# Two expert layers around an attention layer: the experts' products dealt in another order on TensorE, and their gathers dealt anew on GpSimd

## What was changed

In both expert layers TensorE no longer turns the next expert's rows between an expert's two products, but after the second one. The turn of expert 1's rows and its first product go ahead of the index set of expert 7, the last. Of the 32 gathers, two more follow the scatters of expert 0 (4 where there were 2); 2 follow those of expert 1 (3 before), 3 those of expert 2 (3), 3 those of expert 3 (3), 2 those of expert 4 (3) and 2 those of expert 5 (2). The work itself is the same.

```diff
--- before.py
+++ after.py
@@ -279,7 +279,7 @@
         H_B, O_B, RANK_B = (4, 5), (6, 7), (6, 7)
 
         INDEXED = 4
-        GATHERED = (16, 18, 21, 24, 27, 30, 32, 32, 32)
+        GATHERED = (16, 20, 22, 25, 28, 30, 32, 32, 32)
 
         def out_bank(e, h):
             return psum[:, O_B[h] if e else TR[h], :]
@@ -1037,17 +1037,19 @@
                 for e in range(E):
                     if e + 1 < E:
                         passed_of(e + 1)
+                    if e == E - 1:
+                        turn_rows(1)
+                        first_half(1)
                     index_of(e)
                     if e == INDEXED:
                         turn_rows(0)
                         first_half(0)
                     if e == INDEXED + 1:
                         second_half(0)
-                turn_rows(1)
                 for e in range(1, E):
-                    first_half(e)
-                    if e + 1 < E:
-                        turn_rows(e + 1)
+                    if e > 1:
+                        turn_rows(e)
+                        first_half(e)
                     second_half(e)
 
             def attention():
@@ -1419,15 +1421,16 @@
                 for e in range(E):
                     if e + 1 < E:
                         passed_of(e + 1)
+                    if e == E - 1:
+                        rows_in(1)
                     index_of(e)
                     if e == INDEXED:
                         rows_in(0)
                     if e == INDEXED + 1:
                         scale(0)
-                rows_in(1)
                 for e in range(1, E):
-                    if e + 1 < E:
-                        rows_in(e + 1)
+                    if e > 1:
+                        rows_in(e)
                     scale(e)
 
             def attention():
```

## The computation

```python
x = x + 0.5 * _L0_ffn_ref(_layernorm(x), gate_w, ln_w, ln_b, fc1s, b1s, fc2s, b2s)
x = x + _L0_attn_ref(_layernorm(x), Wq, Wk, Wv, Wo, pek, pev)
x = x + 0.5 * _L0_ffn_ref(_layernorm(x), gate_w, ln_w, ln_b, fc1s, b1s, fc2s, b2s)

def _L0_ffn_ref(x, ...):                      # 8 experts, each takes k = 512 of 4096 tokens
    scores = softmax(xf @ gate_w.T)
    vals, idx = top_k(scores.T, k)            # each expert picks its tokens
    y = xf[idx]                               # gather
    y = (y - mean) * rsqrt(var + 1e-5) * ln_w + ln_b
    h = gelu(y @ fc1s[e].T + b1s[e])          # 128 -> 512, the first product
    out = (h @ fc2s[e].T + b2s[e]) * vals     # 512 -> 128, the second product
    xf = xf.at[idx].add(out)                  # scatter-add
```

## The kernel as it stood

| what | value |
|---|---|
| time before, median of 3 runs | 836.47 us (831.04 to 838.86) |
| the profiled execution's own time, and its span | 837.61 us, 835.9 us |
| TensorE matmul busy | 626.4 us (75%) |
| VectorE busy | 477.6 us (57%) |
| ScalarE busy | 268.3 us (32%) |
| GpSimd busy | 263.7 us (32%) |
| chain that ended last, by engine | PE 50%, DVE 18%, POOL 14%, issue 8%, DMA 6% |

### Profiler output for the unedited kernel

One profiled execution on the slowest core, in us unless ns is written; L12 is line 12 of the kernel. 1 busy time (PEld: TensorE's weight loads), 2 busy tenths in 40 slices (PEclk: granted clock), 3 DMA queues, 4 the chain that ended last, 5 costly groups with the idle time before them and its releaser, 6 DMA issues.

```text
span 835.9 us, 24611 instructions
## 1 busy us (share of the span) xinstructions
PE 626.4 (75%) x10720; PEld 481.2 (58%) x10720; DVE 477.6 (57%) x1556; ACT 268.3 (32%) x390; POOL 263.7 (32%) x300
## 2 busy tenths in 40 slices
PE   6456996461755799899988999999878555998461
PEld 2233563350433688798877978889766233555331
DVE  7786231127731668686867676778769887322110
ACT  3651222141532233333332433333321472122120
POOL 2346768643444000000000000005130017768653
PEclk9655799785775579999999999999997755789786
DMA  8434223226398837466756455475352606223222
GB/s 213 131 109 121 49 33 43 32 24 160 115 229 244 131 48 118 66 108 78 110 75 99 81 97 83 88 99 125 83 116 68 201 21 183 62 33 39 36 26 20
DMA packets 104606, 79.32 MB, mean 95 GB/s; under 512 B 25753, under 2 KB 97586, under 8 KB 104370
## 3 DMA queue, kind: packets, MB, share of 16 engines
q1 hardware_dynamic: 91042, 62.78, 36.3%
q0 software_dynamic: 13440, 14.95, 10.8%
q10 hardware_dynamic: 16, 0.00, 0.0%
HBM read 50.64 MB, written 27.01 MB: 93 GB/s over the span
## 4 chain that ended last, share of the span: by engine, by line
PE 50%; DVE 18%; POOL 14%; issue 8%; DMA 6%; ACT 2%; SPq 1%; DVEq 0%; POOLq 0%; ACTq 0%
PE banks L1101 12%; PE banks L1168 7%; PE banks L1158 6%; PE banks L1127 6%; PE banks L1104 5%; POOL out_dram L604 5%; POOL x_mid L604 5%; DVE arena L1335 5%; PE banks L1030 3%; PE banks L1018 3%; DMA key_parts<-arena 3%; POOL arena L592 2%; DMA arena<-table,arena 2%; DVE arena L1483 2%; PE banks L1119 2%
## 5 line engine op out<-in xcount | busy, mean ns | idle before, releaser
L837 ACT ACTIVATE arena<-banks 128x1024 f32<-128x1024 f32 x96 | 101.5, 1057 | 194.8 <-PE banks L1127 194.8
L1483 DVE TRANSPOSE_TENSOR_REDUCE arena<-banks 128x32 f32<-128x1024 f32 x96 | 120.0, 1250 | 44.2 <-PE banks L1104 37.5
L1101 PE MATMUL banks<-arena 128*128 128x32 bf16 x3072 | 127.6, 194 | 12.5 <-DMA arena<-key_parts 5.1
L1101 PEld LDWEIGHTS banks<-arena 128*128 128x128 bf16 x3072 | 107.0, 101 | 35.3 <-issue 31.5
L770 ACT ACTIVATE arena<-banks,arena 128x512 f32<-128x512 f32 x64 | 44.0, 687 | 185.9 <-PE banks L1018 185.9
L652 POOL COPY arena<-arena 128x576 f32<-128x576 f32 x8 | 5.3, 666 | 286.3 <-PE banks L1158 283.4
L1104 PE MATMUL banks<-arena 96*128 96x64 bf16 x1536 | 81.4, 197 | 0.8 <-issue 0.8
L1030 PE MATMUL banks<-arena 128*128 128x128 f32 x512 | 70.6, 304 | 3.6 <-ACT arena L770 3.6
L1030 PEld LDWEIGHTS banks<-arena 128*128 128x128 f32 x512 | 68.7, 219 | 6.7 <-ACT arena L770 6.7
L592 POOL DMA_INDIRECT arena<-table,arena x64 | 62.0, 970 | 30.8 <-issue 18.9
L1018 PE MATMUL banks<-arena 128*128 128x512 f32 x128 | 68.8, 677 | 3.6 <-DVE arena L1416 3.6
(11 more groups left out here) (200 smaller groups left out, 927.7 us busy)
## 6 DMA issues: line engine op xcount, KB each, us to landing
query_parts<-arena SPq DMA_DIRECT2D x8, 768.0 KB, 5.4
arena<-query_parts SPq DMA_DIRECT2D x16, 384.0 KB
table<-arena SPq DMA_DIRECT2D x2, 2176.0 KB, 9.6
arena<-in_L_ffn_fc2s_dram SPq DMA_DIRECT2D x4, 1024.0 KB, 9.9
arena<-query_parts SPq DMA_DIRECT2D x16, 256.0 KB
arena<-query_parts SPq DMA_DIRECT2D x32, 128.0 KB
key_parts<-arena SPq DMA_DIRECT2D x8, 384.0 KB, 6.4
arena<-query_parts SPq DMA_DIRECT2D x16, 192.0 KB
```

What stands on the lines that cost most here:

```text
L837: nc.scalar.activation(dst, psum[:, 2 * r:2 * r + 2, :].rearrange("p u (h n) -> p u h n", h=H), ACT.Exp, scale=HD ** -0.5).then_inc(s_prob, 1)
L1101: pe.matmul(sc[:, :, 2 * a:2 * a + 2], rel_k[:, y:y + P], q_st[:, r, :, q0 + 2 * a:q0 + 2 * a + 2], start=(a == 0), stop=False, skip_group ...
L1483: step(v.tensor_reduce(mp, psum[:, 2 * (s % 3):2 * (s % 3) + 2, :].rearrange("p u (h n) -> p (u h) n", n=32), AX.X, ALU.max, apply_transpo ...
```

## Timing with the edit

The kernel now needs 2.7% less time.

The changed kernel takes 817.25 us (median, 809.27 to 817.87) against 837.62 us before: a ratio of 0.9729, 95% interval 0.9677 to 0.9782, so 2.7% faster. The profiled execution has a span of 815.2 us, 20.7 us shorter than before (835.9 us).

What follows compares the result with a forecast made beforehand. GpSimd's stream of gathers and scatters was taken as the bound in an expert layer. Net gains of 11.8 and 11.1 us, 22.9 us off 836.5 us, gave 813.6 us; with 1 us allowed at expert 2, 814.5 us, range 808 to 823.

Steps and rivals of the forecast that it cites:

- The main cause: GpSimd's idle time before scatters in both expert layers, 16.5 us in the last; 15.6 us of that was to go.
- filled, as forecast, with two more gathers: At expert 1, GpSimd's wait for the scaled output was to be filled with two more gathers.
- What would be given back: At expert 7, last gather to scatters takes 14.7 us against GpSimd's own 10.9 us, so 3.8 us come back.
- a wait at expert 2: Before expert 2's scatters: 1 us allowed, as its output comes only about half a microsecond before GpSimd asks.
- The way to the other side: TensorE waits at each expert, clock down, 14.6 us against GpSimd's 11.3 us: 853 us; chance of slower 0.02.

## Afterwards

### Why the prediction was right

**The main cause, as forecast.** GpSimd's one stream of gathers and scatters bounds each expert layer, and it had stood idle in front of the scatters of experts 1, 5 and 6 (4.15, 4.90 and 7.45 us in the last layer). At experts 5 and 6 the scatters waited because TensorE's program put the second product behind the turn of the next expert's rows, whose last gather GpSimd itself issued late. Expert 1's wait was of another kind: the turn of expert 2's rows waited for nothing there (738.19 us in the last layer), the new order alone left 3.68 and 4.07 us of it, and it was filled, as forecast, with two more gathers. With the change the idle time ahead of the scatters fell from 27.4 to 15.9 us in the last layer and from 26.8 to 15.6 us in the first, for the same 50.4 us of scatters. The layers became 11.5 and 11.1 us shorter, 22.6 us of 246.9. That it is this dependence at expert 6 was shown by moving only the turn of expert 7's rows behind expert 6's second product: of the three long waits only expert 6's (7.45 and 7.24 us) went to the bare 0.3 us of issue, and the kernel took 830.2 us against 839.3 us before on that chip (6.7 us of it in the two layers). TensorE runs its matmuls in program order, and every trace shows the second product behind the turn that precedes it. The Trainium skill, "TensorE: Matmul & The Clock Gate" (Step-by-step: what each phase is for), says that matmuls stay in program order and that only weight loads are pulled ahead.

**The parts.** The new order alone brings 19.5 us in the two layers (818.3 us), the new deal of the gathers alone 14.3 us (823.5 us), both together 20.3 us (818.6 us), and the last index set, put behind expert 1's first product, 2.4 us more in the traces: it removes some 2.8 us of waits at experts 1 and 2, of which 1.0 us is given back at expert 7, and 0.7 us is a wait at expert 0 that it doesn't touch. That is too little for the times to show. The parts don't add up. Either of the first two removes expert 5's wait (4.5 to 4.6 us a layer beyond the issue): the one since expert 5's second product no longer stands behind expert 6's turn, the other since expert 6's last gather comes ahead of expert 4's scatters. Only the order removes expert 6's. Most of what is left is given back at expert 7, whose waits in the two layers sum to 4.8 us with the gathers alone, 7.9 us with the order alone and 11.6 us with both.

**What would be given back.** The prediction named one wait that grows, from expert 7's last gather to its scatters, and summed it from single rows to 14.7 us, against 10.9 us that GpSimd itself needs for that stretch. The trace has 14.98 us: 2.55 to land and reach TensorE, 0.70 for the turn, 0.86 for VectorE, 6.75 for the first product, 0.74 for gelu, 2.11 for half of the second product, 1.00 for the scaling, and 0.27 for the issue. The turn was sized too high (1.12 us), and the first product ("up to 6.13 us") and the half of the second (1.92 us) too low; these misses nearly cancel, which is luck. The landing, at about 2.5 us for 128 rows of 136 words, is somewhat above what the Trainium skill, "DMA: Bandwidth & Descriptors" (Anatomy of one DMA), has as a fixed cost of about 2 us; nothing in the forecast hangs on that figure.

**The sum.** Forecast were 11.8 us in the last layer and 11.1 us in the first; the trace has 11.5 and 11.1. The forecast for the whole, 22.9 us with 1 us allowed for a wait at expert 2, gave 814.5 us, and the median is 817.25 us. The difference isn't in the layers, which gained 22.6 us where 21.9 was forecast: expert 2's wait did not come (0.3 us of issue). The kernel before, run once more beside the changed one, has a median of 837.6 us where the forecast started from 836.5, and the stretches that the change doesn't touch were 1.9 us longer in the profiled run. That is within what one kernel's runs differ by (831 to 839 us for the kernel before).

**The way to the other side.** The rival was that TensorE would wait in the open at each expert, keep the low clock, and at 14.6 us an expert fall behind GpSimd's 11.3 us. TensorE does wait in the open now, 1.32 us for VectorE and 0.78 us for gelu at each of the experts 2 to 6 of the last layer, but an expert takes it 10.3 us from one first product to the next, as the rows of experts 2 and 3 show:

```profile
733.73 3.89 PE L1018 MATMUL banks<-arena 128*128 128x512 f32 x8 [1.32 <-DVE arena L1418]
738.39 3.84 PE L1030 MATMUL banks<-arena 128*128 128x128 f32 x32 [0.78 <-ACT arena L770]
...
743.99 3.89 PE L1018 MATMUL banks<-arena 128*128 128x512 f32 x8 [1.32 <-DVE arena L1418]
```

The granted clock was 1.00 from 728 to 784 us, through all these short gaps. It was low at expert 1's first product (a mean of 0.66 from 722 to 727 us), and fell again in that layer only behind the 3.30 us in which TensorE stood for the last gather.

**Was it the clock?** The granted clock rose from 0.81 and 0.79 in the two layers to 0.88 and 0.85, but that isn't the cause. With the one turn moved it stayed at 0.82 and 0.80, and with the gathers alone it was 0.83 and 0.81, and these kernels had gained 6.7 and 14.3 us in the layers. With the order alone it was 0.87 and 0.85, nearly as with the whole change: the clock follows the order, the gain doesn't. The layers became shorter by what GpSimd's idle time ahead of the scatters lost (11.5 and 11.2 us), so TensorE's speed could only count through those waits. For most of a layer TensorE's speed decides nothing; it decides something at expert 7, and there the changed kernel has the low clock.

### What to carry to other kernels

Where one engine issues the loads for later work and the stores of earlier work from one stream, look at the longest wait of its stores and follow it back: if another engine's program puts the work for a store behind work that needs a later load, the stream waits for itself. Moving the load-dependent step behind the output removes the wait even if it opens short gaps on the engine that isn't the bottleneck; price the new order by its tail, from the last load to the last store, because there nothing hides the chain. And of two edits that remove the same wait only one is paid, so cost them together.

### What the runs showed of the hardware

- With an earlier gather the tail was slower. In the last layer with the new order alone, TensorE came to expert 7's rows with no idle time before their turn, at a granted clock of 1.00, and the first product took 3.89 us; the scatters started 13.7 us after the last gather. With the gathers dealt anew as well, that gather came 1.2 us earlier in the layer, but TensorE had stood 3.0 us for the rows, the same product took 6.57 us (6.71 us with the whole change), and the scatters started 14.8 us after the gather. So nearly all that the earlier gathers had saved there by then was lost again, and that layer took 117.7 us against 117.8. The Trainium skill, "TensorE: Matmul & The Clock Gate" (What's actually happening), has two levels, idle at 1.2 GHz and busy at 2.4 GHz, and the trace of the changed kernel agrees: 1.00 from 728 to 784 us, 0.50 from 788 to 794 us, 1.00 again from 796 us. Other tails show the same product slow behind a stand: 5.93 us after 3.44 us in the changed kernel's first layer, 5.58 us after 2.32 us with the one turn moved, and 6.42 us after 2.69 us at expert 6 with the order alone. No run held the clock up by itself, so the size of the loss is read from these traces and not isolated.
- In the three profiled kernels with the new order, whose code ahead of the layers is the same, the first gather came at 75.3 to 75.6 us, in the other three at 74.2 to 74.5 us. One profile each can't say whether this 1.1 us belongs to the kernels or to the runs; it stays open.
